# A two-layer gated cross-attention block: one program per engine across three stages, with other orders at the start and at the joints

## The edit

The three phase functions return their programs instead of running them, and one Block runs, on each engine, first attention, first ffn and second attention one after the other. The buffers of the stages still share memory; a few semaphore waits are added where a stage's first instructions touch what the stage before still uses, the buffers are laid out in another order, and the two bank pairs of the first ffn are swapped. At the start, transfers are ordered differently, the rounding of the first kv and q weights goes from VectorE to ScalarE in pieces and that of the o weights to GpSimd, and the low part of the context goes from GpSimd to VectorE. The split of the second attention's first q weights goes from the start of its stage to behind the last gate product of the first ffn. Inside the second attention, the order of some operations changes on TensorE, VectorE and ScalarE, mostly in its first two units and in its tail. The hunks below leave out pure changes of indentation.

```diff
-    HEAD_ORDER = [("kv", 0), ("kv", 1)] + [("wk", j) for j in range(8)] + [("vw", 0, 0)]
+    HEAD_WK = [("wk", 2 * c + hp) for hp in range(2) for c in range(CH)]
+    HEAD_ORDER = [("kv", 0), ("kv", 1)] + HEAD_WK + [("vw", 0, 0)]
...
# first attention, sync
         weights("kv")
+        weights("q")
         sp.dma_start(k.gate_raw[:, :], k.d["gates"].to_broadcast([PART, 4])).then_inc(in_small, 16)
-        sp.dma_start(k.bo[:, :], k.d["bo"].to_broadcast([PART, HID])).then_inc(in_small, 16)
         sp.dma_start(k.normw[:, :], k.d["normw"]).then_inc(in_small, 16)
-        weights("q")
...
         weights("o")
+        sp.dma_start(k.bo[:, :], k.d["bo"].to_broadcast([PART, HID])).then_inc(in_bo, 16)
...
         k.ffn0_gate_up(sp, 0)
+        sp.wait_ge(prep_full, HEAD + FILLS * (NKV - 2) + ORDER.index(("wk", 7)) + 1)
+        k.ffn0_gate_up(sp, 1)
...
# first attention, gpsimd, head
         for t in range(NT):
             ln.pool_rstd(pool, 0, t)
-        for i in range(CONV["o"]):
+            if t == 6:
+                pool.wait_ge(o_in, 16)
+                hi_piece("o", 0)
+                lo_piece("o", 0, 0)
+        for i in range(1, CONV["o"]):
+            hi_piece("o", i)
             lo_piece("o", 0, i)
...
# first attention, vector, head
-        head_kv()
-        head_q()
-        dve.wait_ge(in_small, 48)
+        dve.wait_ge(ctx_hi, 1)
+        dve.tensor_tensor(k.ctxT[1][:, :], k.xn_tok[:, :, :].rearrange("p a b -> p (a b)"), f(k.ctxT[0][:, :]),
+                          ALU.subtract).then_inc(ctx_lo, 1)
+        dve.wait_ge(kv_in, 16)
+        bias_copy(dve).then_inc(bias_in, 1)
+        for i in range(CONV["kv"]):
+            head_kv_lo(i)
+        head_q_row()
+        for h in range(3):
+            head_q_shift(h)
+        head_q_lo(0)
+        head_q_shift(3)
+        head_q_lo(1)
         prep(None, ("kv", 0))
+        stats(0)
+        head_q_lo(2)
+        head_q_lo(3)
+        stats(1)
         prep(None, ("kv", 1))
-        for t in range(3):
-            stats(t)
+        prep(None, HEAD_WK[0])
+        stats(2)
         for t in range(NT):
+            if t + 1 < NT:
+                prep(None, HEAD_WK[t + 1])
             if t + 3 < NT:
                 stats(t + 3)
             ln.dve_lo(dve, 0, t, head_bank(t))
-            prep(None, ("wk", t))
-            if t == 5:
-                head_o_hi()
...
# first attention, scalar, head
+        act.wait_ge(kv_in, 16)
+        for i in range(CONV["kv"]):
+            head_hi("kv", i)
+        for h in range(GH):
+            head_q_hi(h)
...
# first attention, tensor, head
+        prep(None, HEAD_WK[0], 0)
         for t in range(NT):
+            if t + 1 < NT:
+                prep(None, HEAD_WK[t + 1], 0)
             ln.pe_turn(pe, 0, t, head_bank(t))
-            prep(None, ("wk", t), 0)
...
# first ffn, vector
+            if n == len(STEPS) - 1:
+                k.attn1_split_q(dve)
# first ffn, tensor
                 pe.wait_ge(gu_wlo, n + 1)
+                if n < 2:
+                    pe.wait_ge(ln.split, NT + 4 + n)
...
# second attention, loads
+    def split_q(dve):
+        hi, lo = (w[:, :, :].rearrange("p a b -> p (a b)") for w in k.w_q)
+        dve.wait_ge(k.a1_in["q"], 16)
+        dve.tensor_copy(hi, raw["q"]).then_inc(k.a1_q_whi, 4)
+        dve.wait_ge(k.a1_q_whi, 4)
+        dve.tensor_tensor(lo, raw["q"], f(hi), ALU.subtract).then_inc(k.a1_q_wlo, 4)
...
# second attention, vector
+                if b % 2 == 0:
+                    v_lo(g, b)
                 if prev:
                     t_lo(u, b, 2)
+                if b % 2 == 1 and not (first and b == 1):
+                    v_lo(g, b)
                 if not (first and b == 1):
-                    kv_lo(g, b, first)
+                    k_squares(g, b)
+                if b == 0 and not first:
+                    w_lo("q", g, 2)
+                    w_lo("q", g, 3)
+                if b % 2 == 0:
+                    cx_lo(g, b)
...
-            dve.wait_ge(arrived["q"], 16)
-            dve.tensor_copy(flat["q"][0][:, :], raw["q"][:, :]).then_inc(whi["q"], CONV["q"])
-            dve.wait_ge(whi["q"], CONV["q"])
-            dve.tensor_tensor(flat["q"][1][:, :], raw["q"][:, :], f(flat["q"][0][:, :]),
-                              ALU.subtract).then_inc(wlo["q"], CONV["q"])
...
# second attention, tensor
+            if not prev:
+                pe.wait_ge(k.f0_x_done, NT - 1)
...
-                        pe.wait_ge(cx_split, 1)
-                        q_proj(n, b, 1, True)
                     pe.wait_ge(k_scaled, n + 1)
...
+                    else:
+                        pe.wait_ge(cx_split, 1)
+                        q_proj(n, b, 1, True)
                     q_turn(n, b, 0, not prev)
...
+                    if not prev:
+                        pe.wait_ge(ln.split, 2 * NT + 6)
                     scores(n, b, 0)
                     scores(n, b, 1)
                     if not prev:
-                        kv_proj(g, 1, False, False)
+                        kv_half(1, 0)
...
+                    else:
+                        kv_half(1, 1)
+                        scores(n, b, 3)
                     turn(n, b, 0)
                     turn(n, b, 1)
+                    if prev:
                     scores(n, b, 3)
...
             def tail(n):
                 u = n - 1
-                turn_2(u, 0)
+                late = ln_tiles(u)
                 ffn1.pe_ag(pe, 0)
+                pe.wait_ge(t_split, 6 * u + 2)
+                ln.pe_turn(pe, *late[1], ln_bank(BATCH - 1, 1))
+                turn(u, 0, 2, late=late[0])
+                ffn1.pe_base(pe, 0)
...
# build
+        a0, f0, a1 = attn0_phase(nc, k, sem, ln), ffn0_phase(nc, k, sem, ln), attn1_phase(nc, k, sem, ln)
+        with nc.Block() as block:
+            @block.tensor
+            def _(pe):
+                a0[4](pe)
+                f0[4](pe)
+                a1[4](pe)
```

More of the change, by code:

```diff
@@ L608, in tensor @@
         body(NKV - 1, False, False)
-    run(nc, sync, gpsimd, vector, scalar, tensor)
+    return sync, gpsimd, vector, scalar, tensor
 def ffn0_buffers(k, scope, sb, pair):
@@ new lines, in sync, with gpsimd, dn @@
+    def sync(sp):
+        for n in range(2, len(STEPS)):
+            k.ffn0_gate_up(sp, n)
+            if n == 6:
+                k.ffn0_down(sp, 2)
+        sp.wait_ge(dn_lo, IC)
+        k.attn1_load(sp, "q")
+        k.attn1_load(sp, "o")
+        sp.wait_ge(gu_wlo, len(STEPS) - 1)
+        k.attn1_load(sp, "kv")
+    def gpsimd(pool):
+        def dn(i):
+            j, p = i // 4, slice(0, width(i))
+            raw, i0, _ = DN[j]
+            pool.wait_ge(dn_hi, j + 1)
+            pool.tensor_tensor(k.w_dn[1][p, i, :], raw[p, (i - i0) * HID:(i - i0 + 1) * HID],
+                               f(k.w_dn[0][p, i, :]), ALU.subtract).then_inc(dn_lo, 1)
+        for n, (half, i) in enumerate(STEPS):
+            if n + 2 < len(STEPS):
+                k.ffn0_w_lo(pool, n + 2)
+            if n < IC - 1:
+                dn(n)
+            if n == IC - 2:
+                dn(IC - 1)
+            p = slice(0, width(i))
+            pool.wait_ge(h_hi, n + 1)
+            pool.tensor_tensor(k.hT[1][p, i, :], k.f_h[p, n % 2, :], f(k.hT[0][p, i, :]), ALU.subtract).then_inc(h_lo, 1)
+            if ln_tiles(n):
+                ln.pool_rstd(pool, *ln_tiles(n)[:2])
+        for t in (4, 5):
+            ln.pool_rstd(pool, 2, t)
@@ new lines, in scalar, with hi @@
+    def scalar(act):
+        def hi(n):
+            half, i = STEPS[n]
+            p = slice(0, width(i))
+            act.wait_ge(h_done, n + 1)
+            act.activation(k.hT[0][p, i, :], k.f_h[p, n % 2, :], ACT.Copy).then_inc(h_hi, 1)
+        for n, (half, i) in enumerate(STEPS):
+            p = slice(0, width(i))
+            act.wait_ge(gu_full, n + 1)
+            act.activation(k.f_tanh[p, n % 2, :], gate_bank[n % 2][p, :], ACT.Tanh, scale=0.5).then_inc(tanh_done, 1)
+            hi(n)
+            if ln_tiles(n - 1):
+                ln.act_norm(act, *ln_tiles(n - 1)[:2])
+            if ln_tiles(n - 2):
+                ln.act_hi(act, *ln_tiles(n - 2))
+        for j in range(2):
+            ln.act_norm(act, 2, 4 + j)
+        for j in range(2):
+            ln.act_hi(act, 2, 4 + j, ln_bank(j))
@@ new lines, in tensor @@
+    def tensor(pe):
+        for n, (half, i) in enumerate(STEPS):
+            w, s = width(i), n % 2
+            pe.wait_ge(gu_wlo, n + 1)
+            if n < 2:
+                pe.wait_ge(ln.split, NT + 4 + n)
+            if n >= 2:
+                pe.wait_ge(h_done, n - 1)
+            wg = [v[:, 0:CH * 2 * w].rearrange("p (c n) -> p c n", c=CH) for v in k.w_gu[s]]
+            for j, bank in enumerate((gate_bank[s], up_bank[s])):
+                for c in range(CH):
+                    last = mm3(pe, bank[0:w, :], [v[:, c, j * w:(j + 1) * w] for v in wg],
+                               [v[:, c, half * 512:(half + 1) * 512] for v in k.xnT], c == 0, c == CH - 1)
```

(289 more changed lines are left out.)

1169 lines of the change are left out of this document (423 added, 746 removed).

## The computation

```python
x = x + tanh(g_xattn[0]) * L0_xattn(layernorm(x), ctx)   # 32 query heads, 8 kv heads, width 128, softmax over 64 keys
x = x + tanh(g_ffn[0]) * L0_ffn(layernorm(x))            # silu(gate) * up, inner width 1376
x = x + tanh(g_xattn[1]) * L1_xattn(layernorm(x), ctx)   # keys are ctx and x (320), q and k rms-normed per head
x = x + tanh(g_ffn[1]) * L1_ffn(layernorm(x))            # x @ base_W.T + top-2 of 28 rank-8 experts
```

## The kernel as it stood

| | before |
|---|---|
| median of 3 runs | 1440.13 us (1435.58 to 1440.22) |
| the profiled execution, own time | 1438.7 us |
| its span | 1436.9 us |
| TensorE busy, matmul | 1385.1 us (96%) |
| VectorE busy | 1042.7 us (73%) |
| ScalarE busy | 796.3 us (55%) |
| GpSimd busy | 501.3 us (35%) |
| DMA traffic | 63.86 MB, mean 44 GB/s |

### Its profile

One profiled execution on the slowest core, in us unless ns is written; L12 is line 12 of the kernel. 1 busy time (PEld: TensorE's weight loads), 2 busy tenths in 40 slices (PEclk: granted clock), 3 DMA queues, 4 the chain that ended last, 5 costly groups with the idle time before them and its releaser, 6 DMA issues.

```text
span 1436.9 us, 25319 instructions
## 1 busy us (share of the span) xinstructions
PE 1385.1 (96%) x8744; PEld 1240.6 (86%) x8744; DVE 1042.7 (73%) x2730; ACT 796.3 (55%) x2210; POOL 501.3 (35%) x623
## 2 busy tenths in 40 slices
PE   4999999999999998999999999999999999999998
PEld 4899989987778877899899999999999999999877
DVE  7777787787623435777787787787787777778775
ACT  4787787774211304565565565565555556556631
POOL 3965565654955512221212212222122221222220
PEclk9999999999999998999999999999999999999999
DMA  5211222211321300100100101001001001000001
GB/s 198 74 62 56 73 73 73 73 59 59 105 59 49 123 1 1 74 1 1 74 1 4 70 0 58 15 0 73 0 0 73 0 0 73 15 31 14 1 8 52
DMA packets 14944, 63.86 MB, mean 44 GB/s; under 512 B 1760, under 2 KB 1760, under 8 KB 10656
## 3 DMA queue, kind: packets, MB, share of 16 engines
q1 hardware_dynamic: 14880, 63.07, 12.5%
HBM read 60.97 MB, written 2.10 MB: 44 GB/s over the span
## 4 chain that ended last, share of the span: by engine, by line
PE 52%; DVE 6%; ACT 3%; issue 1%; POOL 0%; ACTq 0%
PE psum L57 15%; PE psum L58 14%; PE psum L59 14%; PE psum L1393 3%; PE psum L1406 2%; PE psum L1432 2%; ACT p L1256 1%; DVE pT_lo L1022 1%; DVE mx L1059 1%; ACT pT_hi L1231 1%; DVE pT_hi L1026 1%; PE psum L1388 1%; DVE p L1075 1%; PE psum L1509 1%; DVE v_lo L1082 0%
## 5 line engine op out<-in xcount | busy, mean ns | idle before, releaser
L1256 ACT ACTIVATE p<-psum,nb,rq 128x320 f32<-128x320 f32 x256 | 155.3, 614 | 154.5 <-DVE nb L1063 154.5
L57 PE MATMUL psum<-w1q_hi,xnT_lo 128*128 128x256 f32 (+1 forms) x544 | 163.0, 300 | 0.0
L59 PE MATMUL psum<-w1q_hi,xnT_hi 128*128 128x256 f32 (+1 forms) x544 | 157.3, 289 | 0.0
L58 PE MATMUL psum<-w1q_lo,xnT_hi 128*128 128x256 f32 (+1 forms) x544 | 157.1, 289 | 0.0
L982 POOL TENSOR_TENSOR p<-p,rinv 128x640 f32<-128x640 f32 x64 | 80.2, 1254 | 206.0 <-DVE rinv L1069 206.0
L1059 DVE TENSOR_REDUCE mx<-psum 128x2 f32<-128x640 f32 x128 | 104.7, 818 | 4.5 <-PE psum L59 4.5
L1231 ACT ACTIVATE pT_hi<-psum 128x512 fp32r<-128x512 f32 x128 | 69.7, 596 | 66.0 <-PE psum L1393 66.0
L1022 DVE TENSOR_TENSOR pT_lo<-psum,pT_hi 128x512 fp32r<-128x512 f32 x128 | 85.3, 687 | 27.7 <-ACT pT_hi L1231 25.9
L59 PEld LDWEIGHTS psum<-w1q_hi,xnT_hi 128*128 128x128 f32 x544 | 103.8, 191 | 1.3
L57 PEld LDWEIGHTS psum<-w1q_hi,xnT_lo 128*128 128x128 f32 x544 | 104.1, 191 | 1.1
L58 PEld LDWEIGHTS psum<-w1q_lo,xnT_hi 128*128 128x128 f32 x544 | 104.1, 191 | 1.0
(11 more groups left out here) (236 smaller groups left out, 4707.9 us busy)
## 6 DMA issues: line engine op xcount, KB each, us to landing
raw_q<-in_w0q SPq DMA_DIRECT2D x8, 1024.0 KB, 4.8
raw_o<-in_w0o SPq DMA_DIRECT2D x8, 1024.0 KB, 4.7
raw_q<-in_w1q SPq DMA_DIRECT2D x8, 1024.0 KB, 7.5
raw_o<-in_w1o SPq DMA_DIRECT2D x8, 1024.0 KB, 4.8
raw_kv<-in_w_gu SPq DMA_DIRECT2D x10, 512.0 KB, 3.6
raw_gu<-in_w_gu SPq DMA_DIRECT2D x10, 512.0 KB, 3.6
raw_kv<-in_w0kv SPq DMA_DIRECT2D x8, 515.0 KB, 3.3
raw_kv<-in_w1kv SPq DMA_DIRECT2D x8, 512.0 KB, 5.5
```

The lines of the kernel that those rows point to most:

```text
L57: pe.matmul(out, w[1], m[0], start=start, stop=False)
L58: pe.matmul(out, w[0], m[1], start=False, stop=False)
L59: return pe.matmul(out, w[0], m[0], start=False, stop=stop)
L1256: last = act.activation(k.p1[:, tile, 2 * hp + hh, :], s_pair(j)[:, hh, :], ACT.Exp, bias=k.nb[:, i:i + 1], scale=k.rq[:, i:i + 1], accum_ ...
```

## A guess before measuring

The prediction took TensorE to bound the kernel, busy in 1385.1 of 1436.9 us. Its terms summed to minus 16 us, less a little for waits that move elsewhere: 1425 us, range 1417 to 1434.

## Measured

The kernel needs nearly the same time, 0.4% less.

The changed kernel takes 1432.18 us (median of 11 runs, 1429.58 to 1434.02), the kernel before 1438.08 us over its 11 runs. The ratio is 0.996 with a 95% interval of 0.9949 to 0.9972: faster, by 5.9 us.

A forecast was written before the change was run, and what follows sets the result against it.

The forecast's parts named there:

- the start: Start of the kernel: first product 1.3 us earlier and layer norm chain 3 to 4 us earlier, minus 5 us.
- the joints: Between the stages: without a block's end, the next stage's first product no longer waits behind all engines, minus 3 us for two.
- the first units: Start of the second attention: early q weights split and products between waits regain about half of roughly 9 us, minus 5 us.
- the end: Tail, 1370 to 1380 us: the router's products go ahead of the layer norm's turn, minus 2 us.
- the term of the repeated units: Inside the repeated units: forming the low part of v first aims at its 3.6 us wait, minus 1 us.
- The prediction's way to the slower side: 32 repeated units: new engine orders make a 0.6 us wait in each, 19 us, ending at 1443 us; chance of slower 0.03.

## Review

### Why the prediction was wrong

The forecast was a gain of 15 us (1440 to 1425 us), with a chance of 0.87 of faster. Measured were 5.9 us, 0.4%: clear of noise, and well under half. That 1432.18 us lies inside the stated range (1417 to 1434 us) says little, since the range reached to gains as small as 6 us and the kernel before turned out at 1438 us. The direction was right. Of the five terms the start held, the joints were too small, the first units and the end too large, and the term of the repeated units had the wrong sign; the places of the buffers had no term.

**The largest gain is the single program per engine, and two losses, a new wait in the second attention and the new places of the buffers, ate more than half of all that was won.** With three blocks put back and all else kept, the kernel took 1437.61 us beside 1435.86 us of the kernel before: no gain is left. By the times that is about 7 us. In the trace the blocks' ends cost 2.07 us before the first ffn and 2.77 us before the second attention, 4.8 us together. The prediction took 3 us for both joints; the term was right in kind and too small.

**The start** was to give 5 us, and this step held. The first x update comes 4.11 us earlier in the changed kernel's trace. In the five other traces that have the new start it comes at 45.26 to 47.48 us, against 50.91 and 50.98 us in the two with the old one: 3.4 to 5.7 us earlier. The earliest three have a mean granted clock of 0.96 up to there, the latest 0.89. The changed kernel's first product comes 2.36 us earlier (1.3 were forecast) and its first transposes of the layer norm 5.3 us earlier (3 to 4 were forecast). A new wait takes a part back: GpSimd converts a piece of the o weights (25.16 to 27.13 us) ahead of the last layer norm tile, TensorE idles 2.46 us for that tile, and from 30 to 35 us the granted clock is 0.50. The wait is there in all six traces (2.45 to 2.47 us), also in those that gained over 5 us. GpSimd's timeline in the changed kernel, and TensorE's:

```profile
25.16 0.61 POOL L234 CAST w0o_hi<-raw_o 128x512 fp32r<-128x512 f32 x1
25.85 1.28 POOL L239 TENSOR_TENSOR w0o_lo<-raw_o,w0o_hi 128x512 fp32r<-128x512 f32 x1
27.21 0.19 POOL L88 TENSOR_SCALAR ln_rs<-ln_mv 128x1 f32<-128x1 f32 x1
```

```profile
29.52 1.12 PE L110 MATMUL psum<-ident,xn_tok 128*128 128x128 f32 x4 [2.46 <-ACT xn_tok L101]
```

That the piece ahead of the tile causes the wait is read from these rows; a kernel with only this piece moved was not run.

**The first units of the second attention** were to give 5 us, by the early q split and the new order. The stretch from the last x update of the first ffn to the first of the second attention fell from 53.86 to 45.44 us. The joint is 2.77 us of that; with the first unit's old order put back the stretch is 1.66 us longer, with the q split put back 0.86 us. The remaining 3.1 us came back with none of the three. They go with the clock: its mean in this stretch is 0.84 in this trace of the kernel before, 0.90 with the new buffer layout as the only edit to it (there the stretch is already 1.33 us shorter), and 0.93 to 0.97 in all six traces with the new orders. Which part of the change keeps the clock up is open. So the two parts that the prediction named give some 2.5 us by the trace, half of the term. The order may be worth more than that: with the old one put back the median was 1435.31 us, but four of the ten runs took 1430.0 to 1431.1 us at a mean granted clock of 0.996 to 0.998, and six 1435.3 to 1436.7 us at 0.992 to 0.993, and the trace is of one of the four.

**The repeated units** were to give 1 us, and this is the step that failed worst. The prediction took the wait of 3.6 us for the low part of v as aimed at, and put nothing in its sum for what else VectorE's new order delays. The squares of k now run ahead of the low part of the context's v, and TensorE waits for that 1.02 us once per group, 7.3 us in all, where it had waited 0.27 us twice. With the old order put back the seven groups took 721.38 us instead of 725.48 us: a loss of 4.1 us in place of the gain of 1 us. The prediction's way to the slower side, a new wait of 0.6 us in each of the 32 units from the new order (19 us), was the right mechanism at a fifth of its size.

**The buffers' places** were not in the sum at all, though the diff moves them. With the new layout alone the kernel before became slower by 0.2% (1.0009 to 1.0031), about 3 us: 3.33 us in the first attention's groups, 0.67 us in the first ffn, and 1.32 us less in the second attention's groups.

**The end** was to give 2 us; the runs show no gain from its new order. The waits of 1.28 and 1.29 us at the head of the tail left their place, and one of 2.62 us took it: the base products of the second ffn now go ahead, and wait for the low parts of their weights. TensorE before:

```profile
1370.58 0.66 PE L120 MATMUL psum<-ident,xn_tok 128*128 128x128 f32 x4 [1.28 <-DVE pT_lo L1022]
1372.53 0.69 PE L1388 MATMUL psum<-ident,p 128*128 128x128 f32 x2 [1.29 <-DVE xnT_lo L132]
```

VectorE and TensorE after:

```profile
1363.97 1.28 DVE L1047 TENSOR_TENSOR w1q_lo<-raw_q,w1q_hi 128x512 fp32r<-128x512 f32 x2
```

```profile
1365.31 0.50 PE L57 MATMUL psum<-w1q_hi,xnT_lo 128*128 128x512 f32 x1 [2.62 <-DVE w1q_lo L1047]
```

The last stretch became 0.78 us shorter (124.38 to 123.60 us), but its mean granted clock is 0.99 before and 1.00 after. With three blocks put back and this tail kept, the clock was 0.99 there too, and the stretch took 124.92 us.

By the stretches the start (4.1 us), the joints (4.8 us) and the two parts of the first units (2.5 us), less the repeated units (4.1 us) and the buffers (2.7 us), come to an estimate of 4.7 us, beside 5.9 us measured. With the old order of the repeated units and the old places of the first attention's buffers, all else as changed, the kernel took 1425.32 us. That looks like the forecast, but the kernel before took 1436.23 us on that chip: the gain is 10.9 us (0.8%, with an interval of 0.6 to 1.0%). So these two losses are some 5 us of the 9 us that were missing. The rest is not settled by a run; by the traces the first units and the end gave less than was forecast.

### What to carry to other kernels

Ends of blocks between stages cost 2.1 and 2.8 us here, on the engine that bounds the kernel; one program per engine with semaphores at the shared buffers takes them away. When an operation moves ahead in an engine's list, list what it passes: each thing passed comes later by its length, and one of them may be what the bounding engine waits for next. A diff that moves buffers can have a term of its own even where no wait changes (about 3 us here), and it can be measured by moving them alone. Compare stretches at the same granted clock before a gain is put down to an order: the 0.8 us at the end here did not stand up to that.

### What the runs showed of the hardware

The place of operands in the on-chip memory changed the pace of TensorE without any wait: in the first attention, neighbouring 256-column products with the folded k weights started 115.5 ns apart on average before and 120.1 ns apart after the buffers had moved, while TensorE's weight loads took 188 ns and 189 ns. With the first attention's buffers back in their old places it was 117.8 ns. Which property of the addresses does it was not tried. The Trainium skill, in "TensorE: Matmul & The Clock Gate", section "Back-to-back issue gap", gives N / 2.4 + 2.5 ns as the isolated gap at full clock, an estimate of 109.2 ns for 256 columns, and says that in a real stream weight loads and products both set the spacing. The trace lies 6 to 11 ns above it.

The mean granted clock differs from run to run of one kernel, and the time with it. Of 28 runs of the kernel before on one chip, the five with 0.996 took 1433.38 to 1434.02 us (mean 1433.7) and the seven with 0.989 or 0.990 took 1437.86 to 1439.94 us (mean 1438.6). A pair of single traces can therefore stand a few microseconds further apart than the kernels do, as this pair did (8.7 us against 5.9 us); stretches between marks at clock 1.00 are free of it. The Trainium skill, in the same page's section "Terms", puts the penalty at the throttled time times one minus the clock's share. By that rule the two lots would differ by an estimate of some 9 us (0.0065 of 1436 us). The runs show 4.9 us, and the measurement decides. TensorE can idle in such a stretch, and then the lower clock costs it nothing: in the kernel before it does no work at all from 17.0 to 20.8 us, at a granted clock of 0.50. Whether that makes up the difference between the two lots is not shown.
